# Depthwise causal convolution of a Mamba-like layer: four shifted projections on TensorE, or one projection and four taps on VectorE

**Trace summary.** How to read it: one execution, slowest core, us unless ns; L and a number is a source line. 1 busy time by engine, 2 the same in 40 slices (tenths; PEclk the granted TensorE clock), 3 DMA queues, 4 the chain that set the end, 5 groups by cost and what they waited for, 6 DMA issues and landing times. The chain is left out here.

```text
span 2376.7 us, 33091 instructions
## 1 busy us (share of the span) xinstructions
PE 1978.4 (83%) x10712; PEld 1094.5 (46%) x10712; DVE 1416.2 (60%) x2879; ACT 1101.5 (46%) x1799; POOL 802.4 (34%) x579
## 2 busy tenths in 40 slices
PE   4778888888888888699999999999999995777776
PEld 2334434444444444245555455454545553666553
DVE  3544454444544444266766667676766663788876
ACT  2222222222322223366666666566666662555543
POOL 1000000000000000175766757575666654333310
PEclk8898998998988889899999899999999996898997
DMA  4122222222222222444444443434443433122102
GB/s 149 70 80 84 85 84 84 84 84 84 84 84 84 84 80 83 96 107 111 111 111 111 107 115 102 107 106 103 111 111 107 108 84 104 36 62 61 37 2 71
DMA packets 257320, 212.28 MB, mean 89 GB/s; under 512 B 21440, under 2 KB 243648, under 8 KB 257184
## 3 DMA queue, kind: packets, MB, share of 16 engines
q1 hardware_dynamic: 257184, 210.69, 30.5%
HBM read 126.72 MB, written 83.89 MB: 89 GB/s over the span
## 5 line engine op out<-in xcount | busy, mean ns | idle before, releaser
L941 POOL TENSOR_TENSOR s_z<-s_a,s_dtb 128x1024 f32<-128x1024 f32 x256 | 594.9, 2363 | 11.7 <-DMA s_dtb<-dt 9.5
L1017 PE MATMUL s_Y<-s_h,s_cd 128*32 128x256 f32 x2048 | 527.5, 405 | 49.5 <-ACT s_cd L1084 49.5
L1121 DVE TENSOR_TENSOR s_a<-s_h,s_dA 128x512 f32<-128x512 f32 x512 | 327.2, 680 | 66.5 <-ACT s_dA L1059 66.5
L1017 PEld LDWEIGHTS s_Y<-s_h,s_cd 128*32 128x32 f32 x2048 | 214.0, 115 | 302.0 <-issue 112.0
L623 DVE TENSOR_TENSOR m_hid<-m_hb,m_pc 128x512 f32<-128x512 f32 x128 | 88.0, 688 | 379.4 <-PE m_pc L332 314.0
L974 PE MATMUL s_U<-s_dtx,s_bd 32*128 32x256 f32 x2048 | 298.5, 410 | 18.4 <-DMA s_xc<-xc 18.4
L1135 DVE TENSOR_TENSOR s_h<-s_a,s_U 128x512 f32<-128x512 f32 x460 | 294.1, 680 | 1.7 <-PE s_U L974 0.4
L1059 ACT ACTIVATE s_dA<-s_z 128x512 f32<-128x512 f32 x512 | 286.4, 592 | 9.2 <-DVE s_a L1121 1.6
L1051 ACT ACTIVATE s_z<-s_z 128x1024 f32<-128x1024 f32 x256 | 267.5, 1045 | 6.2 <-POOL s_z L941 6.2
L304 POOL TENSOR_SCALAR m_pt<-m_mv 128x4 f32<-128x4 f32 x16 | 3.7, 231 | 781.1 <-DVE m_mv L635 781.1
L323 PE MATMUL m_gu<-m_xnT,m_gate_w 128*128 128x512 f32 x288 | 177.4, 702 | 86.0 <-DVE m_bcd L658 51.8
(11 more groups left out here) (191 smaller groups left out, 2610.9 us busy)
## 6 DMA issues: line engine op xcount, KB each, us to landing
bcd<-m_bcd SPq DMA_DIRECT2D x32, 1024.0 KB, 4.0
s_dtb<-dt SPq DMA_DIRECT2D x256, 128.0 KB, 2.9
s_dtx<-dtx SPq DMA_DIRECT2D x128, 128.0 KB, 3.0
s_bd<-bcd SPq DMA_DIRECT2D x128, 128.0 KB, 3.1
s_cd<-bcd SPq DMA_DIRECT2D x256, 64.0 KB, 2.8
xc<-m_xc SPq DMA_DIRECT2D x16, 512.0 KB, 2.7
G<-m_G SPq DMA_DIRECT2D x16, 512.0 KB, 2.9
dt<-m_dt SPq DMA_DIRECT2D x16, 512.0 KB, 2.9
```

The lines of the kernel that those rows point to most:

```text
L941: pool.tensor_tensor(z[:, t % ZR].rearrange("p (n d) -> p n d", n=4), a16[:], dtb[:, j % RING, t % 4].unsqueeze(1).broadcast_to([P, 4, DI] ...
L1017: mm = pe.matmul(Y[q * B:(q + 1) * B, 0:DI], cd[:, s, q, n * B:(n + 1) * B], h[:, t % HR, n * DI:(n + 1) * DI], start=False, stop=(n == 3) ...
L1121: v.tensor_tensor(a[:, at], h[:, (t - 1) % HR, at], dA[:, at], ALU.mult).then_inc(v_ok.sem, 1)
```

**Starting point.**

| what | value |
|---|---|
| time, median of 3 runs | 2379.23 us (2379.11 to 2381.69) |
| the profiled execution | 2378.54 us, span 2376.7 us, mean granted clock 0.908 |
| PE, DVE, ACT, POOL busy over the span | 1978.4, 1416.2, 1101.5, 802.4 us |
| stretch 400 to 800 us (expert phase): PE, DVE, ACT busy | 327.8, 199.1, 121.8 us; granted clock 0.90 |
| three routing steps on DVE in that stretch (L707, L708, L709) | 169, 162 and 169 ns each |
| silu of one half of xc on ACT (L529, L530) | 687 and 680 ns |
| start of `conv` in two successive turns | 427.34 and 486.57 us |

**Computes.**

```python
xn = x * rsqrt(mean(x * x) + 1e-6) * norm_w
proj = xn @ W_in.T                        # 128 -> 512
x_branch, gate = proj[..., :256], proj[..., 256:]
# depthwise causal convolution over time, 4 taps, 256 channels
xc = conv_general_dilated(x_branch^T, conv_w, (1,), [(3, 0)], feature_group_count=256) + conv_b
xc = xc * sigmoid(xc)
dt = soft_clamp(softplus(xc @ W_dt.T + b_dt)); Bp = xc @ W_B.T; Cp = xc @ W_C.T
...                                       # scan over the 256 steps, output projection, residual
...                                       # mixture of 16 experts plus shared experts on the same x
...                                       # second layer: chunked attention, global attention, ternary FFN
```

**Change tried.** TensorE makes one projection of x with the plain weights (two matmuls of 512 columns in place of eight). ScalarE copies the result from PSUM into a buffer `xb` with room for the halo, and the last 96 columns into the other buffer as the next chunk's halo. VectorE applies the four taps, in `convolve`, one channel half at the end of j=1 and the other at the end of j=2; each tap waits for the one before it. ScalarE takes the silu from `acc` after its step for pair 3 rather than straight from PSUM after pair 1. `gate_rows` waits for the copy and not for xc; `widths` waits for xc. The removed functions of the last hunk (`norms_until`, `norm_at`) were defined twice and are left out here.

```diff
--- before.py
+++ after.py
@@ -104,7 +104,9 @@
         pt = sb("pt", [P, 4, MQ])
         rstd = sb("rstd", [P, 2, MQ])
         xnT = sb("xnT", [P, 2, MT])
-        xrT = sb("xrT", [P, 2, HALO + MT])
+        xrT = sb("xrT", [P, MT])
+        xb = sb("xb", [P, 2, 2, HALO + MT])
+        acc = sb("acc", [P, 2, MT])
         th = sb("th", [P, MQ, E_ALL])
         r = {n: sb("r_" + n, [P, MQ, E_ALL]) for n in
              ("sig", "sc", "msk", "gt", "eq", "cum", "sel", "tw", "c", "r1")}
@@ -124,8 +126,7 @@
         g_out = sb("g_out", [P, MT])
 
         w_in = sb("w_in", [P, 2 * DI])
-        taps = sb("taps", [P, 4, DI])
-        conv_w = sb("conv_w", [P, 4, DI])
+        taps = sb("taps", [P, 2, 4])
         dtbc_w = sb("dtbc_w", [P, 2, DI + 2 * NS])
         b_dt = sb("b_dt", [P, DI])
         mask = sb("mask", [P, B])
@@ -180,6 +181,8 @@
         NW = 4
 
         cv_ps = cnt("cv_ps", 1)
+        xb_ok = cnt("xb_ok", 1)
+        tapped = cnt("tapped", 8)
         xc_ok = cnt("xc_ok", 1)
         gt_ps = cnt("gt_ps", 1)
         G_ok = cnt("G_ok", 1)
@@ -233,7 +236,7 @@
             load(0, 0)
             for dst, src in ((ident, "ident"), (router_w, "router_w"), (e_bias, "e_bias")):
                 sp.dma_start(dst[:], io[src]).then_inc(front_load, 16)
-            for dst, src in ((w_in[:], "w_in"), (taps[:].rearrange("p t c -> p (t c)"), "taps"),
+            for dst, src in ((w_in[:], "w_in"), (taps[:], "taps"),
                              (cols[:, 0:2], "conv_b"), (cols[:, 2:3], "norm_w"), (dtbc_w[:], "dtbc_w"),
                              (b_dt[:], "b_dt"), (mask[:], "mask")):
                 sp.dma_start(dst, io[src]).then_inc(inner_load, 16)
@@ -283,7 +286,7 @@
         @block.gpsimd
         def _(pool):
             pool.memset(mhalf[:], -0.5).then_inc(consts, 1)
-            pool.memset(xrT[:, 0, 0:HALO], 0.0).then_inc(consts, 1)
+            pool.memset(xb[:, 0, :, 0:HALO], 0.0).then_inc(consts, 1)
             pool.wait_ge(consts, 6)
 
             def body(k, p, kk):
@@ -348,21 +351,20 @@
             def conv(k, p, s):
                 pe.wait_ge(xrT_ok.sem, xrT_ok.at(k))
                 for c in range(2):
-                    for t in range(4):
-                        mm = pe.matmul(gu[:, s, c], conv_w[:, t, c * P:(c + 1) * P],
-                                       xrT[:, p, t * B:t * B + MT], start=(t == 0), stop=(t == 3))
+                    mm = pe.matmul(gu[:, s, c], w_in[:, c * P:(c + 1) * P], xrT[:], start=True, stop=True)
                 mm.then_inc(cv_ps.sem, 1)
 
             def gate_rows(k, p, s):
-                pe.wait_ge(xc_ok.sem, xc_ok.at(k))
+                pe.wait_ge(xb_ok.sem, xb_ok.at(k))
                 for q in range(MQ):
                     mm = pe.matmul(gu[:, s, q // 2, q % 2 * DI:(q % 2 + 1) * DI],
-                                   xrT[:, p, HALO + q * P:HALO + (q + 1) * P], w_in[:, DI:2 * DI],
+                                   xrT[:, q * P:(q + 1) * P], w_in[:, DI:2 * DI],
                                    start=True, stop=True)
                 mm.then_inc(gt_ps.sem, 1)
 
             def widths(k, i, s):
                 if i == 0:
+                    pe.wait_ge(xc_ok.sem, xc_ok.at(k))
                     pe.wait_ge(G_ok.sem, G_ok.at(k))
                 else:
                     pe.wait_ge(fq_ok.sem, fq_ok.at(k, 1))
@@ -420,7 +422,7 @@
                     spread(k, p, 0)
                 if has_routing(kk):
                     if kk == -1:
-                        pe.wait_ge(inner_w, 2)
+                        pe.wait_ge(inner_w, 1)
                     else:
                         pe.wait_ge(hb_ok.sem, hb_ok.at(k, 1))
                     conv(k1, p1, 1 - p)
@@ -501,7 +503,7 @@
         def _(act):
             g_ok.give(act)
             cT_ok.give(act)
-            act.wait_ge(inner_w, 2)
+            act.wait_ge(inner_w, 1)
 
             def main(k, p, j, b):
                 s = (p + j) % 2
@@ -525,9 +527,9 @@
                     main(k, p, 1, p)
                 if has_routing(kk):
                     act.wait_ge(cv_ps.sem, cv_ps.at(k1))
-                    act.wait_ge(xc_st.sem, xc_st.at(k1, 0))
-                    act.activation(xc[:, 0], gu[:, 1 - p, 0], ACT.Silu, bias=cols[:, 0:1])
-                    act.activation(xc[:, 1], gu[:, 1 - p, 1], ACT.Silu, bias=cols[:, 1:2]).then_inc(xc_ok.sem, 1)
+                    act.wait_ge(tapped.sem, tapped.at(k, 8))
+                    act.activation(xb[:, 1 - p, :, HALO:], gu[:, 1 - p], ACT.Copy)
+                    act.activation(xb[:, p, :, 0:HALO], gu[:, 1 - p, :, MT - HALO:], ACT.Copy).then_inc(xb_ok.sem, 1)
                 if has_experts(kk):
                     main(k, p, 2, p)
                 if has_routing(kk):
@@ -537,6 +539,12 @@
                                    ACT.Silu).then_inc(G_ok.sem, 1)
                 if has_experts(kk):
                     main(k, p, 3, p)
+                if has_routing(kk):
+                    act.wait_ge(tapped.sem, tapped.at(k1, 8))
+                    act.wait_ge(xc_st.sem, xc_st.at(k1, 0))
+                    act.activation(xc[:, 0], acc[:, 0], ACT.Silu, bias=cols[:, 0:1])
+                    act.activation(xc[:, 1], acc[:, 1], ACT.Silu, bias=cols[:, 1:2]).then_inc(xc_ok.sem, 1)
+                if has_experts(kk):
                     main(k, p, 4, p)
                 if has_routing(kk):
                     act.wait_ge(z_ok.sem, z_ok.at(k1, 2))
@@ -570,8 +578,7 @@
                     act.activation(g_out[:], py[:], ACT.Silu).then_inc(g_ok.sem, 1)
                 if has_norms(kk):
                     act.wait_ge(tp_r.sem, tp_r.at(k + 2))
-                    act.activation(xrT[:, p, HALO:], pf[:, 1], ACT.Copy)
-                    act.activation(xrT[:, 1 - p, 0:HALO], pf[:, 1, MT - HALO:MT], ACT.Copy).then_inc(xrT_ok.sem, 1)
+                    act.activation(xrT[:], pf[:, 1], ACT.Copy).then_inc(xrT_ok.sem, 1)
 
             turns(act, body)
             rows(MCH - 1, 0)
@@ -601,8 +608,16 @@
                 v.tensor_scalar(w_in[:], w_in[:], cols[:, 2:3], None, ALU.mult).then_inc(vset, 1)
                 v.wait_ge(vset, 1)
                 v.sem_inc(inner_w, 1)
-                v.tensor_tensor(conv_w[:], taps[:], w_in[:, 0:DI].unsqueeze(1).broadcast_to([P, 4, DI]),
-                                ALU.mult).then_inc(inner_w, 1)
+
+            def convolve(k, p, c):
+                if c == 0:
+                    v.wait_ge(xb_ok.sem, xb_ok.at(k))
+                    v.wait_ge(xc_ok.sem, xc_ok.at(k - 1))
+                v.tensor_scalar(acc[:, c], xb[:, p, c, 0:MT], taps[:, c, 0:1], None, ALU.mult).then_inc(tapped.sem, 1)
+                for t in range(1, 4):
+                    v.wait_ge(tapped.sem, tapped.at(k, 4 * c + t))
+                    v.scalar_tensor_tensor(acc[:, c], xb[:, p, c, t * B:t * B + MT], taps[:, c, t:t + 1], acc[:, c],
+                                           ALU.mult, ALU.add).then_inc(tapped.sem, 1)
 
             def multiplied(k, p, j, b):
 
@@ -785,6 +800,8 @@
                         weighted(k, p, j)
                         if j < NJ - 1:
                             route(3)
+                    if has_routing(kk) and j < 3:
+                        convolve(k1, 1 - p, j - 1)
                     if has_norms(kk) and j == 5:
                         norms_of(k + 2, p)
                 route(DCH + 1)
@@ -1665,7 +1676,7 @@
     w = lambda n: i["L0_attn_" + n]
     halves = lambda a: c(a.reshape(2, P, -1).transpose(1, 0, 2))
     out["w_in"] = c(w("W_in").T)
-    out["taps"] = c(np.broadcast_to(w("conv_w")[:, 0].T.reshape(1, -1), (P, 4 * DI)))
+    out["taps"] = halves(w("conv_w")[:, 0])
     out["a_log"] = c(np.repeat(w("A_log").T.reshape(4, 4 * DI), B, 0))
     out["out_w"] = halves(w("W_out").T)
     w_b = w("W_B").reshape(4, 4, DI).transpose(1, 0, 2).reshape(NS, DI)
```

More of the change, by code:

```diff
@@ L864, in scan_phase @@
         NTILE = L // 4
[L866 to L870, removed]
         def norms_until(t):
```

**Estimate beforehand.** The prediction took TensorE to set the pace from convolution to widths, with VectorE's added tap chains making it wait. It summed 2379 + 37 + 18 = 2434 us and predicted 2432 us, between 2402 and 2462.

**After the run.** Slower: a run takes 3.4% more time than it did.

| | before | after |
|---|---|---|
| median time | 2379.39 us | 2461.98 us (four runs, 2454.67 to 2468.19) |
| ratio | | 1.0345, 95% interval 1.0317 to 1.0373: slower |
| the profiled execution | 2378.54 us, span 2376.7 | 2467.45 us, span 2465.6 |
| mean turn of the expert phase, start of the convolution to the next | 59.3 us | 64.8 us |
| in it, start of the convolution to start of the first widths | 14.2 us | 16.2 or 17.8 us in alternate turns |

In the two profiled executions the span grows by 88.9 us. 82.4 us of them lie ahead of the scan, in the expert phase. The other 6.5 us come in the scan and the attention, whose code is the same; they were not followed. The four runs of the changed kernel lie in two pairs, 2455 to 2457 and 2467 to 2468 us; the profiled one is of the upper pair, and the median, 2461.98 us, lies between the two.

The account below looks back on a forecast made before the run.

Parts of the forecast that it names:

- the two waits: Expert phase: TensorE waits for VectorE's two tap chains each turn, with new gaps of some 2 and 4 us.
- the term for the clock: Matmuls behind new TensorE gaps run slower; if half the gaps do this, 1.2 us a turn, 18 us more.
- TensorE sets the pace where the work is taken from it: Convolution to first widths: TensorE runs without a gap; twelve of sixteen passes go, about 5.2 us a turn.
- The other way that the prediction weighed: Second half and silus finish while TensorE is busy; 2 to 3 us a turn stay, about 2340 us; faster: chance 0.10.
- A half's taps take 2.4 us: VectorE: three taps of about 0.65 and one of 0.37 us, with waits between, twice a turn.
- The gate projection of pair 2 would wait 1.3 us: After the projection ends at 429.2, gate/up 2 waits for VectorE's product of 429.78, to 430.5.
- 1.8 and 3.1, in the mean 2.5: Later start of the widths: 3.1 us in one kind of turn, about 1.8 where VectorE is ready earlier.
- the prediction had 37: Expert phase: fifteen turns at 2.5 us of delay give 37 us.
- What follows the widths takes the delay over whole: After the widths, VectorE and TensorE alternate in a chain that passes on the full delay, 2.5 us a turn.

**Why the prediction was right, and which terms were off.**

The main cause of the slowdown of 82.6 us (2379.4 to 2462.0 us) is that the four taps run on VectorE as two chains that TensorE has to wait for, twice in each of 15 turns, for 2.1 to 2.2 and 4.5 to 4.6 us, and that TensorE's clock is at half when it comes out of the longer wait, before the projections to dt, B and C (the widths). With only the first of the four taps kept the kernel took 2341.2 us, 121 us less.

The prediction said 2432 us, slower, with 2402 to 2462 as its range; its own terms add up to 2434. The median, 2461.98 us, lies at the very edge, and two of the four runs (2467 and 2468 us) beyond it. The direction and the two waits were foreseen for the right reason; that the time still fell into the range owes something to luck, as the term for the clock, 18 us, was less than half of the 48 measured, and only the width of the range took that up. Point by point:

- **TensorE sets the pace where the work is taken from it, and 5.2 us a turn go.** Right. With three of the four shifted projections left out and nothing put in their place, the time fell to 2304.8 us, 76 us less, 4.9 us in the mean turn (59.3 to 54.4). Against that time, what the change puts in their place costs 157 us, 110 at the full clock and 48 through the clock.
- **The two tap chains stand in TensorE's way and open gaps of some 2 and 4 us.** Right: 2.12 to 2.18 us before the gate projection of pair 3, 4.5 to 4.6 us before the first widths. The other way that the prediction weighed, that the second half and the silus end while TensorE is still busy, did not happen in any of the 16 turns.
- **A half's taps take 2.4 us.** Too small: 2.8 us (0.48 and 2.33 us). The step that failed here is the halving of the times of instructions with 1024 columns. A scalar_tensor_tensor of 1024 columns took 1225 ns, but a tap of 512 took 752, not 612. The page of before already had a better row: a scalar_tensor_tensor of 512 columns whose scalar is a column in SBUF, as a tap's is:

```profile
L1132 DVE SCALAR_TENSOR_TENSOR s_h<-s_a,s_fac,s_U 128x512 f32<-128x512 f32 x52 | 36.6, 745 | 127.6 <-POOL s_fac L954 127.6
```

- **The gate projection of pair 2 would wait 1.3 us for a late product of VectorE in every other turn.** It did not: it starts straight behind the projection, 1.7 us after its start (2.0 in one turn), in all 15 turns. With one shifted projection and no taps it did wait, 1.1 to 1.5 us, in four of 15 turns. This error and the last one nearly cancel. With the gaps filled by matmuls that nobody reads, so that the clock stays up, the widths start 16.1 to 16.2 us after the projection in place of 14.2, 2.0 us a turn later, where the prediction had 1.8 and 3.1, in the mean 2.5. The waits, less what TensorE saves, cost 35 us by the medians (2414.4 less 2378.9) and 31 by the start of the scan in the profiled executions; the prediction had 37.
- **What follows the widths takes the delay over whole.** Right: with the clock kept up, the stretch from the first widths to the next turn is 45.2 us, as in the kernel before.
- **The clock behind the new gaps costs 1.2 us a turn, 18 us.** This is the term that missed: it is 47.6 us, the difference between the change (2462.0 us) and the same kernel with both gaps filled (2414.4 us), and 41 to 53 us by the lower and the upper pair of runs of the change. The prediction let half of the gaps do this at 1.3 us each. The 1.3 us are one turn's 3.39 us less 2.10. The same eight matmuls, behind the same wait of 3.7 us, took 3.3 to 4.2 us in the 15 turns of the kernel before, 3.8 in the mean, and in six of them 4.21, as here:

```profile
390.41 4.21 PE L372 MATMUL m_gu<-m_dtbc_w,m_xc 128*128 128x288 f32 x8 [3.67 <-DVE m_bcd L658]
```

In fact the longer gap was followed by half clock in every turn (the first widths took 4.21 us in all 16, 2.10 to 2.21 before), the gate projection behind them lost another 0.3 to 0.7 us, and the shorter gap was followed by half clock in about every other turn (7 of 15), which delayed the widths by 1.6 us more (17.8 rather than 16.2 us). That makes some 2.5 us a turn behind the longer gap and 0.8 us behind the shorter one.

"TensorE: Matmul & The Clock Gate" of the Trainium skill (Part 1) has the throttled state as the default and activity as what releases it. The kernel with filled gaps agrees: more work on TensorE gave a clock of 0.90 and not 0.83 in this phase, and a shorter time. The same page (HAM oscillation) describes a loop in which a wait in each pass makes the work behind it start cold each time, and this is what the widths did here in 16 of 16 turns.

Not settled: why the four runs of the changed kernel lie in two pairs, 2455 to 2457 and 2467 to 2468 us, with a mean clock of 0.885 and 0.878. The turns in which the shorter gap is followed by half clock may be what differs, but only one of the four was traced. Also not tried is the same change with the taps elsewhere in VectorE's order.

**What to carry to other kernels.**

When work moves from the engine that sets the pace to one with idle time, ask which instruction of the first engine stands behind the new work in the second one's queue, and count every chain: here the second half's taps stood both before xc and before the next product, so that taking xc out of the chain brought 82 us and not the 112 expected, and left the kernel at 2380 us. Price a gap on TensorE as its length plus what the matmuls behind it lose at half clock, which here came to 48 us beside 110: without it the change would have lost 35 us, with it 83. And size a short instruction from a row of the same shape and the same kind of scalar, not by halving a longer one.

**What the runs showed of the hardware that was not expected.**

- A gap on TensorE of 4.5 to 5.0 us was followed by matmuls at half clock in 16 of 16 turns (granted clock 0.50 in the widths of one of them, where it was 1.00 before the change). One of 2.2 us was so in 6 of 15 turns with the taps cut to one, and one of 2.1 to 2.2 us in 7 of 15 turns of the change. Which of them is hit was not explained.
- Matmuls whose result nobody reads made the kernel 47.6 us faster, though they take nothing out and every wait stays.
- A VectorE instruction of 512 float32 columns that also reads a scalar per partition from SBUF took 745 ns in the scan, beside 680 for a tensor_tensor of the same shape and tiles, and 752 as a tap: 65 to 72 ns more. That the scalar is the reason was not isolated. "VectorE: DVE Perf Modes" of the Trainium skill (on the fixed extra latency per instruction) puts a float32 tensor_tensor of 512 columns at 691 ns; by the formula that it gives, an estimated 157 ns of it are fixed. The 680 ns here are near it. Halving the time of an instruction halves such a fixed part too.
